# Reordering GpSimd's work in the odd attention steps, the terms of the projections, and the fetch of the first FFN weights

## The diff under test

In GpSimd's order for an odd step, the normalisation of tile 0 moves ahead of the two weight differences that stood before it, and that of tile 1 comes after one difference instead of three. The same four differences as before are ahead of the normalisation of tile 2. In a projection, the eight matmuls with the weights' rounded part come first and wait only for it; the four with the difference come last and wait for that. The first FFN weights are fetched in the last step but one rather than after the last step, and GpSimd splits their first four pieces before the normalisations of tiles 2 and 3 of the last step, two pieces before each.

```diff
@@ -340,27 +340,33 @@
             iteration(None, N_KV - 1, 0)
             with sp.Fori(0, N_KV - 1) as i:
                 iteration(i, N_KV, group(i, 1))
-            step(None, STEPS - 2, nf=False)
-            step(None, STEPS - 1, ahead=False, nf=False, nf_before=False)
-
-            def of_ffn(f, n):
-                f(None, 0, n)
-
-            for n in range(NF_ATT, NF_ATT + 2):
-                of_ffn(load_codes, n)
-                of_ffn(load_scales, n)
-            sp.wait_ge(sem("wo_split"), 4 * ITS)
-            for i in range(PAIRS):
-                if i:
-
-                    sp.wait_ge(sem("gateup_split"), i * 4)
-                    sp.wait_ge(sem("down_split"), i * 2)
+            def load_wf(i):
 
                 for k in range(2):
                     sp.wait_ge(sem(f"nf_stored{k}"), 16 * NF_OF_TILE * (i + 1))
                 sp.dma_start(wf_raw.rearrange("p t m d -> p (t m d)").rearrange("p (n c) -> p n c", c=CH),
                              w_ffn[2 * NF_OF_TILE * i:2 * NF_OF_TILE * (i + 1)].rearrange("n p c -> p n c")
                              ).then_inc(sem("wf_loaded"), 16)
+
+            def first_wf():
+                sp.wait_ge(sem("wo_split"), 4 * ITS)
+                load_wf(0)
+
+            step(None, STEPS - 2, first_wf, nf=False)
+            step(None, STEPS - 1, ahead=False, nf=False, nf_before=False)
+
+            def of_ffn(f, n):
+                f(None, 0, n)
+
+            for n in range(NF_ATT, NF_ATT + 2):
+                of_ffn(load_codes, n)
+                of_ffn(load_scales, n)
+            for i in range(PAIRS):
+                if i:
+
+                    sp.wait_ge(sem("gateup_split"), i * 4)
+                    sp.wait_ge(sem("down_split"), i * 2)
+                    load_wf(i)
 
                 if 2 <= i <= NF_PAIRS + 1:
                     for n in range(NF_ATT + NF_PER_PAIR * (i - 2), NF_ATT + NF_PER_PAIR * (i - 1)):
@@ -478,6 +484,25 @@
                 pool.tensor_tensor(p, p, rsum[:, j, :, None].broadcast_to([P, 4, P]),
                                    ALU.mult).then_inc(sem("normalised"), 1)
 
+            def split_wf(i, off, kinds, name, at=0, to=None):
+                n = 2 * len(kinds)
+                if i is not None:
+                    waits_end()
+                for a, (t, m) in list(enumerate((t, m) for t in range(2) for m in kinds))[at:to]:
+                    raw = wf_raw[:, t, m, :]
+                    pool.tensor_scalar(wf_hi[:, t, m, :], raw, 1.0, 0.0, ALU.mult, ALU.add
+                                       ).then_inc(sem(name + "_rounded"), 1)
+
+                    pool.wait_ge(sem(name + "_rounded"), (off * n + a + 1) if i is None else i * n + (off * n + a + 1))
+                    pool.tensor_tensor(wf_lo[:, t, m, :], raw, wf_hi[:, t, m, :].bitcast(F32),
+                                       ALU.subtract).then_inc(sem(name + "_split"), 1)
+
+            def first_wf(at, to):
+
+                pool.wait_ge(sem("proj_ready"), 6 * STEPS)
+                pool.wait_ge(sem("wf_loaded"), 16)
+                split_wf(None, 0, (0, 1), "gateup", at, to)
+
             def iteration(i, it, nf=True):
 
                 c = 2 * it
@@ -487,15 +512,17 @@
                 if nf:
                     nf_lines(i, c, 0)
                     nf_lines(i, c, 1)
-                if nf:
-                    split_qkv(i, it + 1, 0, 2)
                 normalise(i, c + 1, 0)
                 if nf:
-                    split_qkv(i, it + 1, 2, 3)
+                    split_qkv(i, it + 1, 0, 1)
                 normalise(i, c + 1, 1)
                 if nf:
-                    split_qkv(i, it + 1, 3, 4)
+                    split_qkv(i, it + 1, 1, 4)
+                else:
+                    first_wf(0, 2)
                 normalise(i, c + 1, 2)
+                if not nf:
+                    first_wf(2, 4)
                 normalise(i, c + 1, 3)
                 if nf:
                     split_qkv(i, it + 1, 4, 6)
@@ -510,20 +537,6 @@
                 iteration(i, 1)
             iteration(None, ITS - 1, nf=False)
 
-
-            def split_wf(i, off, kinds, name):
-                n = 2 * len(kinds)
-                if i is not None:
-                    waits_end()
-                for a, (t, m) in enumerate((t, m) for t in range(2) for m in kinds):
-                    raw = wf_raw[:, t, m, :]
-                    pool.tensor_scalar(wf_hi[:, t, m, :], raw, 1.0, 0.0, ALU.mult, ALU.add
-                                       ).then_inc(sem(name + "_rounded"), 1)
-
-                    pool.wait_ge(sem(name + "_rounded"), (off * n + a + 1) if i is None else i * n + (off * n + a + 1))
-                    pool.tensor_tensor(wf_lo[:, t, m, :], raw, wf_hi[:, t, m, :].bitcast(F32),
-                                       ALU.subtract).then_inc(sem(name + "_split"), 1)
-
             def wf_down(i, off):
                 split_wf(i, off, (2,), "down")
 
@@ -536,10 +549,6 @@
                 pool.wait_ge(sem("down_ready"), of_pair(i, p, TILES, TILES))
                 wf_down(i, p + 1)
 
-
-            pool.wait_ge(sem("proj_ready"), 6 * STEPS)
-            pool.wait_ge(sem("wf_loaded"), 16)
-            split_wf(None, 0, (0, 1), "gateup")
             wf_down(None, 0)
             pair_ahead(None, 0)
             for p in range(1, NF_PAIRS + 1):
@@ -1180,16 +1189,23 @@
 
             def project(i, c, piece, bank):
 
+
                 toks = slice(STEP * (c % 2), STEP * (c % 2) + STEP)
-                if c % 2 == 0:
-                    pe.wait_ge(sem("qkv_split"), times(i, c, 3, piece + 1))
+                ps = ps_r[bank][:]
 
                 def part(w, k):
                     a = (piece * KC + k) * HD
                     return w[:, a:a + HD]
-                product(ps_r[bank][:], [
-                    ((part(qkv_hi, k), part(qkv_lo, k)), (xnT_hi[:, k, toks], xnT_lo[:, k, toks]))
-                    for k in range(KC)]).then_inc(sem("proj_ready"), 1)
+                if c % 2 == 0:
+                    pe.wait_ge(sem("qkv_rounded"), times(i, c, 3, piece + 1))
+                for k in range(KC):
+                    pe.matmul(ps, part(qkv_hi, k), xnT_hi[:, k, toks], start=(k == 0), stop=False)
+                    pe.matmul(ps, part(qkv_hi, k), xnT_lo[:, k, toks], start=False, stop=False)
+                if c % 2 == 0:
+                    pe.wait_ge(sem("qkv_split"), times(i, c, 3, piece + 1))
+                for k in range(KC):
+                    last = pe.matmul(ps, part(qkv_lo, k), xnT_hi[:, k, toks], start=False, stop=(k == KC - 1))
+                last.then_inc(sem("proj_ready"), 1)
 
 
             def values_of(i, c):
```

More of the change, by code:

```diff
@@ L342, in _ @@
                 iteration(i, N_KV, group(i, 1))
-            step(None, STEPS - 2, nf=False)
+            def load_wf(i):
+                for k in range(2):
+                    sp.wait_ge(sem(f"nf_stored{k}"), 16 * NF_OF_TILE * (i + 1))
+                sp.dma_start(wf_raw.rearrange("p t m d -> p (t m d)").rearrange("p (n c) -> p n c", c=CH),
+                             w_ffn[2 * NF_OF_TILE * i:2 * NF_OF_TILE * (i + 1)].rearrange("n p c -> p n c")
+                             ).then_inc(sem("wf_loaded"), 16)
+            def first_wf():
+                sp.wait_ge(sem("wo_split"), 4 * ITS)
+                load_wf(0)
+            step(None, STEPS - 2, first_wf, nf=False)
             step(None, STEPS - 1, ahead=False, nf=False, nf_before=False)
```

## What the kernel has to compute

```python
x = x + attention(layernorm(x), wq, wk, wv, wo)      # x: 2 x 1024 x 512, f32
    # 32 query heads, 8 key/value heads of 128; sliding window of 64 keys, causal
    s = einsum('bhgnd,bhmd->bhgnm', qg, k) / sqrt(128); p = softmax(mask(s)); o = p @ v
    return o @ wo.T
x = x + ffn(layernorm(x))                            # weights are 4-bit codes times a scale per 64
    g = x @ Wg.T; u = x @ Wu.T; return (silu(g) * u) @ Wd.T      # 512 -> 1792 -> 512
```

## Where the time went without the edit

| | before |
|---|---|
| median of 3 runs, us | 1629.76 |
| profiled execution, us | 1631.25 |
| its span, us | 1629.7 |
| TensorE busy, us (share) | 1580.1 (97%) |
| GpSimd busy, us (share) | 818.0 (50%) |
| mean granted clock of TensorE, share of full speed | 0.993 |
| one even step, 949.8 to 983.3 us: length, TensorE busy, clock | 33.5, 33.5, 1.00 |
| the odd step after it, 983.3 to 1019.5 us: length, TensorE busy, clock | 36.2, 34.39, 0.95 |

### Its profile

One profiled execution on the slowest core, in us unless ns is written; L12 is line 12 of the kernel. 1 busy time (PEld: TensorE's weight loads), 2 busy tenths in 40 slices (PEclk: granted clock), 3 DMA queues, 4 the chain that ended last, 5 costly groups with the idle time before them and its releaser, 6 DMA issues.

```text
span 1629.7 us, 26675 instructions
## 1 busy us (share of the span) xinstructions
PE 1580.1 (97%) x7864; PEld 1336.6 (82%) x7864; DVE 1104.9 (68%) x1992; ACT 650.0 (40%) x1815; POOL 818.0 (50%) x1234
## 2 busy tenths in 40 slices
PE   9999999999999999999999999998999999999999
PEld 8887888888888888778888888887778888888887
DVE  4676767677677777777677776777636675774323
ACT  3654445455444555545455454544421121111110
POOL 4655555564556546455554655552215476573200
PEclk9999999999999999999999999999999999999999
DMA  5444454444454444445444444433302031121002
GB/s 200 152 143 143 144 166 148 140 149 148 148 172 132 137 139 151 143 147 163 148 137 151 150 146 162 155 126 115 104 0 71 27 96 55 43 77 45 0 0 103
DMA packets 182162, 194.67 MB, mean 119 GB/s; under 512 B 20192, under 2 KB 147168, under 8 KB 178016
## 3 DMA queue, kind: packets, MB, share of 16 engines
q1 hardware_dynamic: 172896, 178.33, 33.4%
q10 hardware_dynamic: 9216, 15.73, 3.9%
HBM read 121.11 MB, written 57.15 MB: 109 GB/s over the span
## 4 chain that ended last, share of the span: by engine, by line
PE 37%; issue 20%; POOL 18%; SPq 10%; DMA 8%; DVE 5%; ACT 1%; POOLq 0%; ACTq 0%; DVEq 0%
PE ps_r L1148 16%; PE ps_o L1148 10%; PE ps_s L1148 9%; POOL probs L478 7%; SPq L289 7%; DMA w_ffn_dram<-nf_line 4%; POOL nf_line L462 4%; POOL qkv_lo L433 4%; DMA turn_dram<-turned 3%; SPq L251 2%; DVE turned L922 1%; DVE pT_lo L831 1%; POOL nf_line L455 1%; POOL nf_line L471 1%; POOL nf_line L456 1%
## 5 line engine op out<-in xcount | busy, mean ns | idle before, releaser
L1148 PE MATMUL ps_r<-xnT_hi,qkv_hi 128*128 128x512 f32 x768 | 305.7, 398 | 0.8 <-POOL qkv_lo L433 0.5
L1148 PE MATMUL ps_r<-xnT_lo,qkv_hi 128*128 128x512 f32 x768 | 301.3, 392 | 0.0
L1148 PE MATMUL ps_r<-xnT_hi,qkv_lo 128*128 128x512 f32 x768 | 301.2, 392 | 0.0
L652 ACT ACTIVATE probs<-probs,negmax 128x128 f32<-128x128 f32 x512 | 198.7, 389 | 159.7 <-DVE negmax L901 159.7
L478 POOL TENSOR_TENSOR probs<-probs,rsum 128x512 f32<-128x512 f32 x128 | 133.2, 1041 | 190.9 <-DVE rsum L909 190.1
L1148 PE MATMUL ps_r<-wo_hi,oT_hi 128*128 128x512 f32 x512 | 205.0, 400 | 0.0
L462 POOL TENSOR_SCALAR nf_line<-nf_line 128x256 f32<-128x256 f32 x420 | 190.1, 453 | 26.3
L1148 PE MATMUL ps_r<-wo_lo,oT_hi 128*128 128x512 f32 x512 | 199.6, 390 | 0.0
L1148 PE MATMUL ps_r<-wo_hi,oT_lo 128*128 128x512 f32 x512 | 199.4, 390 | 0.0
L922 DVE STREAM_TRANSPOSE turned<-probs 128x512 f32<-128x512 f32 x128 | 90.4, 706 | 126.8 <-POOL probs L478 126.6
L455 POOL TENSOR_SCALAR nf_line<-nf_q 128x256 f32<-128x256 int32 x84 | 36.7, 436 | 269.7 <-issue 192.7
(11 more groups left out here) (94 smaller groups left out, 3540.7 us busy)
## 6 DMA issues: line engine op xcount, KB each, us to landing
turn_dram<-turned SPq DMA_DIRECT2D x160, 256.0 KB, 2.0
pT_lo<-turn_dram SPq DMA_DIRECT2D x512, 64.0 KB, 2.0
w_raw<-w_qkv_dram SPq DMA_DIRECT2D x15, 1536.0 KB, 6.6
w_raw<-w_o_dram SPq DMA_DIRECT2D x16, 1024.0 KB, 5.3
vshift<-vtile ACTq DMA_DIRECT2D x48, 256.0 KB, 3.5
nf_q<-codes_dram SPq DMA_DIRECT2D x84, 128.0 KB, 2.5
nf_am<-absmax_dram SPq DMA_DIRECT2D x168, 64.0 KB, 2.6
w_ffn_dram<-nf_line SPq DMA_DIRECT2D x84, 128.0 KB, 1.8
```

The lines of the kernel that those rows point to most:

```text
L652: last = act.activation(probs[:, j, t, :], probs[:, j, t, :], ACT.Exp, bias=negmax[:, j % 2, t:t + 1], accum_out=rowsum[:, j, t:t + 1])
L1148: last = pe.matmul(ps, s, m, start=(a == 0), stop=(a == n - 1))
```

## A guess before measuring

The prediction took TensorE, busy 97% of the span, to bound the kernel. Its terms, 15 (odd steps) + 2 (late rounding) + 4 (clock) - 2 (end of attention), made 19 us less: 1611 us, range 1603 to 1619 us in 8 cases of 10.

## Timing with the edit

The kernel now needs 0.9% less time.

The changed kernel takes 1619.3 us, the median of 4 runs (1616.16 to 1622.58), against 1632.6 us for 4 runs of the kernel before (1629.65 to 1637.75). The ratio is 0.991 with a 95% interval of 0.9886 to 0.9934, that is 14.7 us less (1632.6 times 0.009); the two medians differ by 13.3 us. It was the fastest of the four, with a mean granted clock of 0.996; the other three took 1618.43 to 1622.58 us at 0.993 to 0.995.

What follows compares the result with a forecast made beforehand.

Steps and rivals of the forecast that it cites:

- What the gain is, and its main cause: Odd steps of attention: tiles 0 and 1 ready about 2.5 us sooner, but tile 2 and TensorE's wait only about 1.0 us.
- Fifteen steps: TensorE's wait for probability tile 0: about 1.0 us less in each of some 15 odd steps, 15 us together.
- The failed step: One odd step where GpSimd no longer stands before a late rounding of weights: 2 us more gain.
- The clock, 4 us: Matmuls return to full speed where a shorter gap no longer lowers the granted clock: 4 us gained.
- The projections, 0 us: Taking the weights' differences last in a projection gives nothing by itself, as they were ready in nearly every step.
- The end of attention, a cost of 2 us: FFN weights' split leaves the path, 1.9 us gained; two pieces before tile 3 cost about 4 us; net 2 us lost.
- 21 less 2 us: The forecast's gains of 15 + 2 + 4 us, less the net 2 us lost at the end of attention.

## Review

### Why the prediction was right in its main mechanism and too large in its sum

It forecast 1611 us, 19 us less; measured were 1619.3 us, with a ratio of 0.991 that is 14.7 us less, and 0.3 us above the 1619 us that its range ended with. (Taken from the 1629.76 us that the forecast started from, the ratio gives 1615.1 us.) The terms, one by one; waits and stretches are those of one profiled execution of each kernel:

- **What the gain is, and its main cause.** The prediction said that the earlier tiles 0 and 1, about 2.5 us, do not arrive at TensorE, and that only GpSimd's idle time of 1.03 us ahead of tile 2 does. That is what happened, and it is the main cause of the outcome: with tile 0 and tile 1 ahead of the weight differences, GpSimd fills that idle time, tile 2 comes 1 us sooner, and the wait of TensorE's product with the values fell by 1.08 us in the mean of twelve odd steps, 3 to 13 and 19 to 29 (22.96 to 9.96 us). VectorE makes the difference of tile 0 behind the transpose of tile 3, which follows the reciprocal of tile 3, which follows the transpose of tile 2: before and after, TensorE's product began 4.34 us behind GpSimd's start on tile 3. With tile 0 kept as late as before and only tiles 1 and 2 sooner, the kernel still took 12 us less than before (1621.34 against 1633.53 us). With tiles 0 and 1 as in the change, two differences fewer ahead of tile 2 and the FFN weights fetched and split late as before, it took 1605.13 us; the same kernel with all four differences ahead of tile 2 took 1617.41 us, 12.3 us more, and its waits for probability tiles were 19.2 us against 6.1 us.
- **Fifteen steps.** "15 odd steps at 1.0 us" was too many: twelve gave 13.0 us. The 17 waits of 28.6 us that the forecast gave to the odd steps stood in only 13 of them, and 4.2 us stood in three even steps, where 4.0 us remained. In steps 1 and 15 GpSimd idled ahead of tile 0, and the old order used that time for two of the four differences. Now all four lie between tile 0 and tile 2, so tile 2 starts 7.0 us behind tile 0 and not 5.5 us. In step 1 a new wait of 1.64 us came of it, in a step that had none.
- **The failed step: 2 us more in the step with the late rounding.** The prediction said that tile 0, no longer held by a late rounding of weights, would bring 2 us there, and took the longest wait of 3.2 us for its sign. The late rounding was in step 15, and that step brought nothing: from TensorE's first transposes in step 14 to those in step 15 it took 37.85 us before and 37.89 us after, with the wait for the normalised input there now 2.08 us and not 0.45. The wait of 3.2 us was in step 3, where GpSimd comes late from the decoding, and it stayed 2.9 us. Steps 1 and 15 together took 1.6 us instead of giving 2.
- **The clock, 4 us.** Before, four of ten iterations (each an even and an odd step) took 70.7 us in the mean and the six others 69.4 us. In each of the four the granted clock stood at 0.50, the lower level of 1.2 GHz, right behind the wait for tile 0: from 1006.5 to 1009 us after a wait of 1.81 us, and likewise behind waits of 3.19, 1.98 and 2.52 us. After the change no iteration was so long and the clock did not fall in any of them, nor did it in these steps of the four further kernels that were run, whose waits there were mostly shorter. That is four times 1.3, about 5 us, and the larger part of the 8.6 us of busy time that went. Another 1.7 us of busy time went between steps 13 and 19, where before the clock had also fallen once, to 0.55 from 550 to 552 us, behind a wait of 2.08 us for the normalised input. The changed kernel had the same wait, 2.09 us, without a fall, and another kernel with the same order in the odd steps had the fall again, so that part is chance and no effect of the change. The length of the wait alone does not tell where the clock falls: after 1.81 us it fell, but before the change the iteration after a wait of 2.09 us was a short one (69.16 us), and so was, with the change, the one after 2.87 us (68.14 us). How much clock the change gave back in other executions is open: three more of the changed kernel had a mean clock of 0.993 to 0.995, against 0.996 in the profiled one.
- **The projections, 0 us.** Right. In a kernel with GpSimd's new order and the FFN weights late as before, the old order of the three terms took 1616.35 us and the new one 1617.41 us, with overlapping runs.
- **The end of attention, a cost of 2 us.** The mechanism was right and the size too small: 3.2 us. TensorE's wait for the normalised input grew from 5.56 to 9.89 us, 4.3 us; with the weights fetched and split late again it was 5.6 us. The 1.9 us of the split weights did come back, but right behind the long wait came a new one of 0.89 us for a probability tile. The forecast put 4 us there, for the two pieces of FFN weights, 3.9 us long, that GpSimd now splits ahead of tile 3. That this came so close to 4.3 us is partly luck: those two pieces made tile 3 only 2.95 us later, not 3.9, as GpSimd had idled 0.88 us there before (tile 3 started 4.87 us behind tile 2 and not 1.92 us). The two pieces ahead of tile 2, which the forecast did not count, made tile 2 0.95 us later, and VectorE's slower normalisation added 0.4 us.

In the profiled executions TensorE stands 18.45 us ahead of before at its first waiting transposes in the last step (1134.05 against 1115.60 us), and loses 3.2 us of that at the end; the forecast was 21 less 2 us. A further part of the distance to 1611 us is the base: the forecast started from 1629.76 us, and with a fourth run the median before is 1632.6 us.

### What to carry to other kernels

Where an engine works in program order, a piece of work made sooner arrives only if the instructions that stand between it and its user come sooner too: find the last of them that waits, and look at the idle time ahead of what it waits for. Here that idle time, 1.03 us, and not the 2.5 us by which the first tiles moved, was the gain of a step; to take two of the four differences that still stood ahead of tile 2 behind it was worth another 12 us. Work put "into a gap" ahead of a tile costs what it is longer than the gap, if another engine waits for that tile in order: at the end of attention two pieces of 3.9 us ahead of tile 3, where GpSimd had idled 0.88 us, made it 2.95 us later.

### What the runs showed of the hardware

Some of VectorE's operations take longer beside GpSimd's. The subtraction that makes the difference of tile 0 takes 0.68 us alone and 1.70 us while GpSimd makes weight differences. The timelines of VectorE and GpSimd in the kernel with two differences fewer ahead of tile 2 (1605.13 us):

```profile
978.09 4.25 POOL L440 TENSOR_TENSOR qkv_lo<-w_raw,qkv_hi 128x512 fp32r<-128x512 f32 x3
...
979.48 1.70 DVE L840 TENSOR_TENSOR pT_lo<-pT_lo,pT_hi 128x512 fp32r<-128x512 f32 x1
981.11 1.50 DVE L856 TENSOR_TENSOR nf_line<-nf_line 128x256 f32<-128x256 f32 x1
982.54 0.41 DVE L857 TENSOR_TENSOR nf_line<-nf_line 128x256 f32<-128x256 f32 x1
982.87 0.68 DVE L840 TENSOR_TENSOR pT_lo<-pT_lo,pT_hi 128x512 fp32r<-128x512 f32 x1
```

The second long one ends at 982.61 us, 0.3 us behind the end of GpSimd's differences (978.09 plus 4.25), and once GpSimd has stopped they are short: the same line takes 0.68 us at 982.87 us. A transpose, which reads one tensor, took 0.71 us beside the same differences (978.25 us) as it did elsewhere. VectorE's busy time is 1125.5 us here against 1106.7 us in the same kernel with all four differences ahead of tile 2 (1617.41 us). The two normalisations of the FFN's input in the last step likewise took 2.36 us together beside GpSimd's split, and 0.99 us in the same place before the change. That fits the 0.4 us by which TensorE now starts later behind the transpose of tile 3 (2.82 us, 1126.15 minus 1123.33, against 2.39 us, 1140.26 minus 1137.87).

The long subtraction also stands right ahead of TensorE's product in the odd steps: it took 1.66 us before the change and 1.69 us after it, as GpSimd makes differences again as soon as it has normalised tile 3. By the 0.68 us that it takes alone, about 1 us of each such wait comes from this, an estimate that no run tested.

The Trainium skill, page "SBUF — State Buffer", section "Who interferes with whom", says that a VectorE instruction with two inputs in SBUF contends with a GpSimd instruction that reads SBUF, and that the one issued second blocks until the first ends. The durations of the subtraction, which has two inputs in SBUF, agree with it: 1.70 us beside GpSimd's differences and 0.68 us alone.
